# V's bias added once to the masked prefix state, bias rows loaded later, and a new order of work on every engine

**Trace summary.** The page is one execution under the profiler, slowest core; times in us unless marked ns, Lnnn a source line. Parts: engine busy times, 40 slices in busy tenths (PEclk is TensorE's granted clock), DMA queues, the critical chain, the costliest instruction groups (busy, mean ns, idle before and its releaser), DMA issues.

```text
span 93.4 us, 2409 instructions; the slowest of 8 cores (92.2 to 93.4 us)
## 1 busy us (share of the span) xinstructions
PE 84.3 (90%) x924; PEld 74.3 (80%) x924; DVE 74.0 (79%) x182; ACT 63.0 (67%) x112; POOL 53.1 (57%) x64
## 2 busy tenths in 40 slices
PE   3808967999999999999999999999999999999960
PEld 3707756988888859889888889879989988888850
DVE  0428799998789969998989959988998985962660
ACT  5143497999959999999936986392674854955200
POOL 7230324969955961889999991380013090699430
PEclk9999999999999999999999999999999999999997
DMA  0979999999999400000000000000000000000023
GB/s 18 195 202 271 356 307 299 318 302 346 340 351 353 135 28 0 0 0 0 7 0 0 4 7 0 7 0 0 0 11 0 0 0 7 0 0 0 0 95 130
DMA packets 4131, 9.54 MB, mean 102 GB/s; under 512 B 404, under 2 KB 2068, under 8 KB 3608
## 3 DMA queue, kind: packets, MB, share of 16 engines
q1 hardware_dynamic: 4120, 9.40, 32.1%
HBM read 8.87 MB, written 0.52 MB: 101 GB/s over the span
## 4 chain that ended last, share of the span: by engine, by line
PE 81%; DMA 7%; DVE 6%; SPq 2%; issue 1%
PE bank L1119 29%; PE bank L1287 8%; PE bank L1288 7%; DMA wmod_t<-in_w_mod_a 7%; PE bank L1088 5%; PE bank L1130 5%; PE bank L1165 4%; PE bank L1307 4%; PE bank L1305 4%; PE bank L1252 4%; PE bank L1029 4%; PE bank L1069 2%; PE bank L1059 2%; DVE q_own L725 2%; DVE stats L667 1%; PE bank L1215 1%
## 5 line engine op out<-in xcount | busy, mean ns | idle before, releaser
L346 POOL TENSOR_TENSOR turned<-turned 128x512 f32<-128x512 f32 x10 | 14.1, 1421 | 0.4 <-DVE turned L696 0.3
L1287 PE MATMUL bank<-n_hi,w 128*128 128x256 f16 x64 | 14.2, 273 | 0.0
L1288 PE MATMUL bank<-n_lo,w 128*128 128x256 f16 x64 | 14.2, 272 | 0.0
L1119 PE MATMUL bank<-wa_hi,n_hi 128*128 128x256 f16 x80 | 12.1, 273 | 1.4 <-DVE n_hi L682 1.4
L696 DVE TENSOR_TENSOR turned<-bank,rope 128x1024 f32<-128x1024 f32 x10 | 12.2, 1221 | 1.0 <-PE bank L1119 0.4
L387 POOL TENSOR_TENSOR wa<-n 128x512 f16<-128x512 f32 x7 | 8.9, 1299 | 6.5 <-ACT n L570 6.5
L1029 PE MATMUL bank<-mean_mat 128*128 128x128 f32 x66 | 10.8, 326 | 1.5 <-POOL mean_mat L322 1.5
L352 POOL TENSOR_TENSOR n_lo<-o,n_hi 128x512 f16<-128x512 f32 x7 | 8.9, 1282 | 5.5 <-DVE n_hi L682 5.5
L1119 PE MATMUL bank<-wa_lo,n_hi 128*128 128x256 f16 x80 | 12.0, 273 | 0.0
L1119 PE MATMUL bank<-wa_hi,n_lo 128*128 128x256 f16 x80 | 12.0, 273 | 0.0
L1029 PEld LDWEIGHTS bank<-mean_mat 128*128 128x128 f32 x66 | 10.2, 241 | 1.5 <-POOL mean_mat L322 1.5
(11 more groups left out here) (123 smaller groups left out, 197.5 us busy)
## 6 DMA issues: line engine op xcount, KB each, us to landing
x_sb<-in_x SPq DMA_DIRECT2D x8, 256.0 KB, 8.1
wf<-in_w_up SPq DMA_DIRECT2D x1, 1024.0 KB, 12.1
wf<-in_w_down SPq DMA_DIRECT2D x1, 1024.0 KB, 16.4
wmod<-in_w_mod_b SPq DMA_DIRECT2D x1, 1024.0 KB, 19.6
wf<-in_w_gate SPq DMA_DIRECT2D x1, 1024.0 KB, 21.4
wmod_t<-in_w_mod_a SPq DMA_DIRECT2D x1, 512.0 KB, 6.9
wa<-in_w_qg SPq DMA_DIRECT2D x1, 512.0 KB, 8.5
wa<-in_w_k SPq DMA_DIRECT2D x1, 256.0 KB, 7.8
```

Source lines behind the costliest of these rows:

```text
L346: nc.gpsimd.tensor_tensor(pairs(rot[:, u % 2]), pairs(rot[:, u % 2]), pairs(neg[:, u % 2])[:, :, ::-1], ALU.add)\
L1119: last = nc.tensor.matmul(dst[:, s], n[:, g, c, s * P:(s + 1) * P], w[:, c, cols], start=start and s == 0 and c == 0, stop=stop and c == D ...
L1287: nc.tensor.matmul(dst[:, e], w[:, c, ee], h2_hi[:, i, c], start=c == 0, stop=False)
L1288: last = nc.tensor.matmul(dst[:, e], w[:, c, ee], h2_lo[:, i, c], start=False, stop=c == DC - 1)
```

**Timings so far.**

| | value |
|---|---|
| time, median of 3 runs | 95.23 us (94.97 to 95.45) |
| profiled execution: time | 95.18 us |
| profiled execution: span of the slowest core | 93.4 us |
| PE busy | 84.3 us (90%) |
| DVE busy | 74.0 us (79%) |
| ACT busy | 63.0 us (67%) |
| POOL busy | 53.1 us (57%) |
| share of PE in the chain that ended last | 81% |

**Computes.**

```python
h = layernorm(x) * (1 + ca) + sa
q, k, v, g = h @ Wq.T + bq, h @ Wk.T + bk, h @ Wv.T + bv, sigmoid(h @ Wg.T + bg)
q, k = elu(rope(q)) + 1, elu(rope(k)) + 1
# chunks of 64 tokens, each head
S = S + k_chunk.T @ v_chunk;  Z = Z + k_chunk.sum()
out = g * (q @ S) / (q @ Z + 1e-6)
x = x + ga * (out @ Wo.T + bo)
h = layernorm(x) * (1 + cb) + sb
x = x + gb * ((silu(h @ Wu3.T) * (h @ Wg3.T)) @ Wd3.T)      # Wu3, Wg3, Wd3 ternary
```

**Change tried.**

`project` leaves out the two bias matmuls for V of the prefix groups 0 to 5. V's bias comes in once more by two loads as a broadcast row (`v_bias`), is scaled and masked on VectorE, multiplied with the sum of K and added to the masked prefix state. V of the own groups, and K, Q and G, keep their bias matmuls. The load of the bias rows moves behind the fourth load of x, and the call orders of the engines change. The numbers of filler matmuls stay: 17 `fill_open`, 5 `fill_masked`, 10 `fill_copied`.

```diff
@@ project (PE)
-                pe.wait_ge(bias_lo, 1)
-                for s in range(TILES):
-                    n, w = divmod(cols.start, 2 * D)
-                    nc.tensor.matmul(dst[:, s], pick[:, n], bias_a[:, w:w + D], start=False, stop=False, skip_group_check=True)
+                if cols != V or g >= PG:
+                    pe.wait_ge(bias_lo, 1)
+                    for s in range(TILES):
+                        n, w = divmod(cols.start, 2 * D)
+                        nc.tensor.matmul(dst[:, s], pick[:, n], bias_a[:, w:w + D], start=False, stop=False, skip_group_check=True)
@@ DVE
+            def mask_value_bias():
+
+                dve.wait_ge(s_bv, 32)
+                dve.wait_ge(s_mask, 16)
+                nc.vector.scalar_tensor_tensor(v_bias[:], v_bias[:], S_O, mask[:, 0:DC, 0:QF], ALU.mult, ALU.mult).then_inc(v_bias_made, 1)
+
             def mask_prefix():
 
                 dve.wait_ge(pre_summed, PG)
-                nc.vector.tensor_tensor(pre_state[:], ps_pre, mask[:, 0:DC], ALU.mult).then_inc(pre_masked, 1)
+                nc.vector.tensor_tensor(pre_state[:], ps_pre, mask[:, 0:DC], ALU.mult).then_inc(pre_biased, 1)
+                dve.wait_ge(v_bias_made, 1)
+                nc.vector.tensor_tensor(bias_sum[:], ps_pre[:, :, QF:QF + 1].broadcast_to([P, DC, QF]), v_bias[:], ALU.mult).then_inc(bias_summed, 1)
+                dve.wait_ge(pre_biased, 1)
+                dve.wait_ge(bias_summed, 1)
+                nc.vector.tensor_tensor(pre_state[:, :, 0:QF], pre_state[:, :, 0:QF], bias_sum[:], ALU.add).then_inc(pre_masked, 1)
@@ SP, loads
+            def load_value_bias(u):
+
+                sp.dma_start(v_bias[QF * u:QF * (u + 1)].rearrange("p c n -> p (c n)"), b_v[u].broadcast_to([QF, DC * QF])).then_inc(s_bv, 16)
...
+            sp.dma_start(small[:], small_t).then_inc(s_small, 16)
             load_x(ORDER[0])
-            sp.dma_start(small[:], small_t).then_inc(s_small, 16)
-            load_biases()
             load_x(ORDER[1])
             sp.dma_start(wmod_t[:].rearrange("p c n -> p (c n)"), w_mod_a).then_inc(s_wmod_a, 16)
             load_x(ORDER[2])
             load_x(ORDER[3])
+            load_biases()
             sp.dma_start(wa32[:, :, K], w_k.rearrange("p (c n) -> p c n", c=DC)).then_inc(s_wk, 16)
...
@@ ACT, order
             condition()
-            bias_high()
             normalise(0)
             normalise(1)
             modulate_first(0)
+            bias_high()
             key_weights_high()
@@ DVE, order
+            condition()
             tile_stats(0)
             mean_var(0)
+            spread_valid()
             scale_valid()
-            bias_low()
-            condition()
             tile_stats(1)
+            spread_condition()
             mean_var(1)
             modulation()
             tile_stats(2)
             tile_stats(3)
             mean_var(2)
+            norm_high(0)
             key_weights_low()
-            norm_high(0)
-            spread_valid()
+            bias_low()
             value_weights_low()
...
             mask_prefix()
+            elu_one(8)
             gate_num(0, 0)
             gate_num(0, 1)
             divide(0, 0)
             divide(0, 1)
-            elu_one(8)
+            mask_state(1, 0)
             elu_one(9)
-            ternary(1)
-            mask_state(1, 0)
             mask_state(1, 1)
+            ternary(2)
             residual(0, 0)
             residual(0, 1)
             normalise_second(0, 0)
+            gate_num(1, 0)
             normalise_second(0, 1)
-            gate_num(1, 0)
             gate_num(1, 1)
             divide(1, 0)
             divide(1, 1)
             ternary(3)
+            modulate_low(0)
             modulate(0)
-            modulate_low(0)
@@ PE, order from the end of the prefix sum
-            sum_prefix(4)
             sum_prefix(5)
+            project_half("v", 7)
+            fill_masked()
             numerator_states(0)
             numerator(0)
-            project_half("v", 7)
+            fill_masked()
+            sum_kv(1)
+            project_half("g", 7)
+            turn_output(0, 0)
             fill_masked()
             fill_masked()
             fill_masked()
-            fill_masked()
-            fill_masked()
-            turn_output(0, 0)
-            sum_kv(1)
             turn_output(0, 1)
             project_output(0, 0)
             turn_queries(1)
             project_output(0, 1)
-            project_half("g", 7)
+            fill_copied()
             numerator_states(1)
             numerator(1)
+            fill_copied()
+            fill_copied()
             turn_norm(0, 0)
             fill_copied()
             fill_copied()
-            fill_copied()
-            fill_copied()
-            fill_copied()
+            turn_norm(0, 1)
             fill_copied()
             fill_copied()
             fill_copied()
             turn_output(1, 0)
-            turn_output(1, 1)
-            turn_norm(0, 1)
             fill_copied()
             fill_copied()
+            turn_output(1, 1)
             project_output(1, 0)
```

More of the change, by code:

```diff
@@ L79, in constants, with block_kernel @@
     return rope, mask, np.eye(P, dtype=np.float32)
-def block_kernel(nc, x, small_t, rope_t, w_mod_a, w_mod_b, w_k, w_v, w_qg, b_attn, w_out, b_out, w_up, w_gate, w_down,
+def block_kernel(nc, x, small_t, rope_t, w_mod_a, w_mod_b, w_k, w_v, w_qg, b_attn, b_v, w_out, b_out, w_up, w_gate, w_down,
                  mask_t, out):
@@ L162, in block_kernel @@
         pre_state = sb("pre_state", [P, DC, QW])
+        v_bias = sb("v_bias", [P, DC, QF])
+        bias_sum = sb("bias_sum", [P, DC, QF])
         den = sb("den", [P, TILES, H])
@@ L224, in block_kernel @@
         bias_hi, bias_lo = sem("bias_hi"), sem("bias_lo")
+        s_bv, v_bias_made, bias_summed, pre_biased = sem("b_v_loaded"), sem("v_bias_made"), sem("bias_summed"), sem("pre_biased")
         wk_hi_made, wk_lo_made, wv_hi_made, wv_lo_made, wqg_hi_made, wqg_lo_made = [
@@ L292, in _ @@
             load_x(ORDER[3])
+            load_biases()
             sp.dma_start(wa32[:, :, K], w_k.rearrange("p (c n) -> p c n", c=DC)).then_inc(s_wk, 16)
             sp.dma_start(wa32[:, :, V], w_v.rearrange("p (c n) -> p c n", c=DC)).then_inc(s_wv, 16)
+            sp.dma_start(wa32[:, :, 2 * D:4 * D], w_qg.rearrange("p (c n) -> p c n", c=DC)).then_inc(s_wqg, 16)
             load_rope(0)
-            sp.dma_start(wa32[:, :, 2 * D:4 * D], w_qg.rearrange("p (c n) -> p c n", c=DC)).then_inc(s_wqg, 16)
+            load_x(ORDER[5])
             load_x(ORDER[4])
-            load_x(ORDER[5])
             sp.dma_start(wf32[:, 0], w_up).then_inc(s_wf[0], 16)
             sp.dma_start(wo32[:].rearrange("p c n -> p (c n)"), w_out).then_inc(s_wo, 16)
+            load_value_bias(0)
             load_x(ORDER[6])
+            load_x(ORDER[7])
+            sp.dma_start(wmod[:].rearrange("p c n -> p (c n)"), w_mod_b).then_inc(s_wmod_b, 16)
+            sp.dma_start(mask[:].rearrange("p c n -> p (c n)"), mask_t).then_inc(s_mask, 16)
+            load_value_bias(1)
             load_rope(1)
-            sp.dma_start(mask[:].rearrange("p c n -> p (c n)"), mask_t).then_inc(s_mask, 16)
-            load_x(ORDER[7])
             sp.dma_start(wf32[:, 2], w_down).then_inc(s_wf[2], 16)
-            sp.dma_start(wmod[:].rearrange("p c n -> p (c n)"), w_mod_b).then_inc(s_wmod_b, 16)
+            sp.dma_start(bo_rows[:], b_out.broadcast_to([P, D])).then_inc(s_wo, 16)
             sp.dma_start(wf32[:, 1], w_gate).then_inc(s_wf[1], 16)
-            sp.dma_start(bo_rows[:], b_out.broadcast_to([P, D])).then_inc(s_wo, 16)
             sp.wait_ge(first_made, 1)
@@ L414, in _ @@
             add_rope(6)
-            output_weights()
-            add_state(0, 0)
             bias_residual(0)
             add_rope(7)
+            add_rope(8)
+            add_state(0, 0)
             add_state(0, 1)
+            output_weights()
             add_state(0, 2)
             add_state(0, 3)
-            add_rope(8)
             add_rope(9)
@@ L594, in _ @@
             values(1)
+            sum_abs(0)
             normalise(4)
-            sum_abs(0)
+            sign(1)
             other_weights_high(1)
-            normalise(5)
             values(2)
@@ L601, in _ @@
             modulate_first(4)
-            sign(1)
+            sum_abs(1)
             exp(2)
-            sum_abs(1)
+            normalise(5)
+            normalise(6)
             values(6)
             modulate_first(5)
-            normalise(6)
+            exp(3)
             normalise(7)
-            exp(3)
+            modulate_first(6)
+            gate_tanh(0)
             gate_magnitudes()
-            modulate_first(6)
             exp(4)
+            modulate_first(7)
             sign(2)
-            modulate_first(7)
-            gate_tanh(0)
             sign(3)
@@ L621, in _ @@
             exp(6)
+            values(4)
             sign(4)
-            values(4)
```

(100 more changed lines are left out.)

**Estimate beforehand.** The prediction took TensorE's almost gapless chain from first projection to last down matmul as the bound, if other engines keep up. 95.2 - 1.3 - 0.3 + 0.5 = 94.1 us, with 93.3 to 95.1 us in 8 cases of 10.

**Effect.** The edit cost 1.6% of the run time.

The changed kernel takes 96.79 us (median of 4 runs, 96.50 to 97.36) where before takes 95.34 us (94.97 to 95.62). The ratio is 1.0162, with a 95% interval of 1.0098 to 1.0226: slower by 1.5 us.

A forecast was written before the change was run, and what follows sets the result against it.

The forecast's parts named there:

- TensorE's twelve matmuls give 1.3 us: Two bias matmuls removed from each of six V projections, 0.22 us per pair in TensorE's chain, give back 1.3 us.
- the start gives 0.3 us: Before the first projection, modulation weights land some 0.4 us earlier without the bias rows' load ahead; counted gain 0.3 us.
- this tight place: Before the first projection's middle, the low bias, 0.69 us, and its ScalarE half move in; start's gain still counted 0.3 us.
- the stretch behind the prefix state gives back only 0.5 us: From finished prefix state to feed-forward layer, VectorE nearly full, added operations and a later first numerator cost 0.5 us.
- Fillers on TensorE hide part of that: Before the first up matmul, fillers partly hide the serial last division, ternary cut and modulation; 0.5 us given back.
- the two added VectorE operations cost 0.3 us each: Between prefix state and feed-forward layer, VectorE gets two more small operations, about 0.3 us each like the masking.
- The way to the other side: VectorE paces the stretch, numerator about 1.6 us later, late bias row stalls first projection half a microsecond: 95.9 us; slower 0.10.

**Why the prediction was wrong.**

The prediction said 94.1 us with three terms: 1.3 us back from twelve removed matmuls, 0.3 us from an earlier start, 0.5 us given back between the prefix state and the feed-forward layer. Measured were 96.79 us against 95.34, ratio 1.0162 (1.0098 to 1.0226).

**The main cause is the new order of the engines' work.** With the orders and loads alone, and V's bias added by the old matmuls, the kernel took 96.94 us against 95.6, ratio 1.0127 (1.0086 to 1.0168). The removed matmuls could not make up for it: of the 1.25 us that they freed on the way to the prefix state, 0.85 us was lost again in new waits behind it.

**That TensorE's twelve matmuls give 1.3 us: nearly right in size.** Taken out of the old kernel alone, with nothing in their place, they gave 1.1 us (94.53 against 95.6, ratio 0.9892). Within the new orders, the way from the modulation weights to the masking of the prefix state is 45.10 us with them and 43.85 us without: 1.25 us. The distance from matmul to matmul in the chain, 0.11 us, and not a matmul's duration, was the right price.

**That the start gives 0.3 us: it gave nothing, and the orders in it cost.** The weights came at 9.00 us and not 9.40 by the medians, which may in part be chance: with the old loads three kernels had 9.1 to 9.4 us, with the new ones five had 8.8 to 9.2. But from the weights to the third product of the first projection it is 6.4 us now and was 5.9 before. The low half of the K weights, 0.60 us in the chain, and that of the bias rows, 0.70 us, now follow each other ahead of the first projection's middle, and TensorE's early first matmul is followed by a wait. The prediction had named this tight place and priced it too low. Later, four transposes placed right behind a piece of the prefix sum took 0.59 us three times, where 0.44 us is what they take elsewhere; for this the prediction had no term. Together this is the 0.95 us by which the way from the weights to the masking, 45.10 us with the orders alone, is longer than before's 44.15.

**That the stretch behind the prefix state gives back only 0.5 us: the step that failed.** It grew from 14.70 to 16.55 us, by 1.85. "Fillers on TensorE hide part of that" was never checked against what each wait is for. With the orders alone the stretch is 15.70, so 1.0 us is the order. Of it 0.57 us is TensorE's wait ahead of the second numerator for the first group's residual, a wait that the gate projection had covered before. Most of the rest lies in pieces of TensorE's chain that are 0.1 to 0.2 us longer with new neighbours: two fillers behind the first numerator 0.42 us and not 0.22, the first eight matmuls of the gate projection 0.98 and not 0.87, the second output projection 1.86 and not 1.73.

The other 0.85 us came with the removed matmuls. They brought the prefix sum's end forward, and GpSimd was not ready: `output_weights`, 1.28 us, stands between the second and the third addition to the state, and TensorE waited 0.49 us ahead of the first numerator on seven of eight cores. Four of these also had a gap of 0.39 to 0.67 us in the middle of the gate projection, where no wait of the program stands. The one core with neither has 15.7 us, as with the orders alone. With that one call moved behind the four additions both were gone, the stretch fell to 16.00 us on every core and the time to 96.18 us, ratio 1.0063 (1.0019 to 1.0108). What makes the gap in the gate projection stays open; on just those four cores a 16 KB instruction packet came some 2 to 3 us later than on the others, and no run tested whether that is the reason.

**That the two added VectorE operations cost 0.3 us each: right only by their place.** In the changed kernel they took 0.28 and 0.34 us and nobody waited for them, since the V projection stood in between. The same arithmetic and its loads in the old orders took 97.6 us against 95.6, ratio 1.0205, which is 3.1 us more than with the matmuls simply out. Its masking of the bias took 1.36 us beside GpSimd's `output_weights`, its addition 0.94 us beside `add_rope`, and TensorE waited 0.96 us and 1.0 us for their consequences. On three cores, the slowest among them, TensorE waited up to 1.4 us more after the last load of x, which stood behind the V bias loads there and came late; how much of that is the loads' doing was not tested. Putting the stretch alone back into its old order on TensorE, ScalarE and VectorE, with all else of the change kept but `output_weights`, which stood behind the additions, gave 96.56 us: on three cores that addition was back on the path (1.03 us), and on five TensorE waited 0.94 us, by the times for GpSimd's additions to the state. So neither part of the change is good in the company of the old rest. The Trainium skill, page "SBUF — State Buffer", section "Who interferes with whom", says that a VectorE instruction with two SBUF inputs contends with a GpSimd instruction that reads SBUF; its section "Summary: rules for kernel authors" adds that the second one to issue fully blocks until the first finishes. The traces agree: the masking that began 0.24 us after GpSimd's operation ended 0.15 us after it, and the one that began 0.16 us ahead of GpSimd's took 0.28 us.

**The way to the other side that the prediction named** was the numerator behind the V projection, with VectorE's pace and a half microsecond at the start: 95.9 us, with a chance of 0.10 for slower by over 0.5%. It named the right stretch and, with the half microsecond at the start, one right piece. It did not see GpSimd's call between the additions, nor the residual's wait. Ahead of the result, both could have been read from the whole diff: for each call that moves, which semaphore does the call behind it wait for, and what stood in between.

What stays open is what makes those pieces of TensorE's chain longer and the gap in the gate projection, and whether V's bias can pay with another order: the best kernel of these with the bias added, at 96.18 us, is still slower than before.

**What to carry to other kernels.**

On an engine whose chain has no gap, removed work comes back only if every other engine on that path is ready as much earlier; check the waits of the next few calls for each engine, GpSimd's list included, since moving a single 1.3 us call from between two links of a chain gave 0.6 us here. Filler matmuls that nobody reads may mark the places where the path is not TensorE's, and a move there is better judged by the latency from engine to engine than by TensorE's sum; no run here took fillers out, so this is advice and not a result. Time a new order and new arithmetic apart, each with the other kept, because here the order cost 1.3 us alone, the arithmetic with its loads 2.0 us alone, and both together 1.5 us.

**What the runs showed of the hardware.**

A VectorE operation on two SBUF tensors took up to five times as long when it began while a GpSimd operation ran: the 128x128 masking of the bias took 0.28 us when it began first and 1.36 us when it began 0.24 us into one; the 128x128 addition took 0.29 us at the least, 0.34 us when it began in the last 0.2 us of one, and 0.93 to 1.03 us when 0.8 or 0.9 us of it was left. Each of the long ones ended 0.14 to 0.15 us after the GpSimd operation did. The 128x128 multiplication with the sum of K, which reads one of its inputs from PSUM, took 0.28 us beside the same `add_rope` that held up the addition after it.

The granted clock fell on three cores of the changed kernel's profiled execution while TensorE had only transposes and fillers, between the start and the first projections. Stretches of core 0 (busy us and instructions of PE, PEld, DVE, ACT, POOL, then the granted clock, the DMA share and GB/s):

```profile
5.00:10.00 5.00, 2.65 (x16) 1.96 (x14) 3.12 (x19) 1.57 (x3) 2.06 (x4) 0.85 0.87 267
10.00:12.00 2.00, 1.83 (x9) 1.63 (x10) 1.97 (x10) 1.76 (x5) 0.00 (x0) 0.50 1.04 315
```

0.50 is the lower level, 1.2 GHz. TensorE had stood idle for 1.9 us ahead of 7.40 us on this core; on core 1 it stood idle for 2.5 us and the clock stayed at 1.00. The low clock cost 0.2 us at most: the third product of the first projection starts 6.55 and 6.62 us after the weights on cores 0 and 5, and 6.40 us on core 1, and the way from the weights to the masking of the prefix state is 43.9, 44.0 and 43.8 us. The bias rows' low half, which that projection waits for, is ready 6.1 us after the weights on all three.
